# Four buffers for the exponentials instead of three, and the buffers rearranged to hold the fourth

**Trace summary.** How to read it: one execution, slowest core, us unless ns; L and a number is a source line. 1 busy time by engine, 2 the same in 40 slices (tenths; PEclk the granted TensorE clock), 3 DMA queues, 4 the chain that set the end, 5 groups by cost and what they waited for, 6 DMA issues and landing times. The chain is left out here.

```text
span 937.1 us, 21120 instructions
## 1 busy us (share of the span) xinstructions
PE 854.3 (91%) x7504; PEld 501.8 (54%) x7504; DVE 785.9 (84%) x1467; ACT 727.3 (78%) x964; POOL 398.0 (42%) x831
## 2 busy tenths in 40 slices
PE   6866777899999999999999999999999999999998
PEld 5743553445555555555555555555555555555565
DVE  4978999888989898898989898988898989889621
ACT  3665898787879787888888887888887979888722
POOL 3974552333444342534343343333443435243452
PEclk9986997799999999999999999999999999999999
DMA  6695999999999999999999999999999999999900
GB/s 189 181 226 106 183 198 167 170 179 164 180 181 180 184 178 189 176 182 184 182 175 183 184 184 182 172 187 181 187 178 173 191 184 176 177 173 181 183 9 12
DMA packets 580762, 160.43 MB, mean 171 GB/s; under 512 B 559664, under 2 KB 579632, under 8 KB 580656
## 3 DMA queue, kind: packets, MB, share of 16 engines
q1 hardware_dynamic: 576000, 151.85, 94.2%
q10 hardware_dynamic: 4656, 7.22, 2.6%
HBM read 14.30 MB, written 2.10 MB: 17 GB/s over the span
## 5 line engine op out<-in xcount | busy, mean ns | idle before, releaser
L651 ACT ACTIVATE ints<-kept,bias,s_all 128x2048 uint16<-128x2048 f32 x171 | 357.8, 2093 | 85.4 <-DMA turns<-ints 42.1
L801 DVE CUSTOM_DVE_ANT_0 kept<-X,zero,mx 128x1024 f32<-128x1024 f32 x256 | 327.6, 1280 | 42.2 <-DVE mx L801 30.0
L801 DVE CUSTOM_DVE_ANT_0 kept<-X,zero 128x1024 f32<-128x1024 f32 x256 | 311.5, 1217 | 24.7 <-ACT ints L651 15.0
L525 POOL TENSOR_SCALAR bias<-mx,nsq_all 128x1 f32<-128x1 f32 x256 | 69.3, 271 | 419.2 <-DVE mx L801 410.0
L1014 PE MATMUL X<-k_cols,q_cols 64*128 64x512 bf16 x512 | 203.3, 398 | 26.6 <-DVE mx L801 18.3
L1014 PE MATMUL X<-k_cols,q_swap 64*128 64x512 bf16 x512 | 203.3, 398 | 21.8 <-DVE mx L801 20.1
L651 ACT ACTIVATE early<-kept,bias,s_all 128x2048 uint16<-128x2048 f32 x85 | 177.9, 2093 | 38.8 <-POOL bias L525 25.0
L1141 PE MATMUL OB<-d_w,h_both 128*128 128x256 f32 (+1 forms) x544 | 153.5, 400 | 0.0
L1108 PE MATMUL FU<-gu_w,xn_t 128*128 128x352 f32 x384 | 137.2, 480 | 2.2 <-DVE h_both L891 2.1
L1054 PEld LDWEIGHTS OB<-v_rows,turns 128*128 128x128 f16 x2736 | 91.6, 96 | 87.3 <-issue 86.7
L1100 PE MATMUL FG<-gu_w,xn_t 128*128 128x352 f32 x384 | 138.0, 482 | 0.0
(11 more groups left out here) (139 smaller groups left out, 912.1 us busy)
## 6 DMA issues: line engine op xcount, KB each, us to landing
turns<-ints SPq DMA_TRANSPOSE x342, 3.3
k_cols<-kept SPq DMA_DIRECT2D x16, 256.0 KB, 5.1
q_swap<-q_cols SPq DMA_DIRECT2D x32, 128.0 KB, 2.7
early<-early SPq DMA_TRANSPOSE x170, 3.3
gu_w<-in_w_gate ACTq DMA_DIRECT2D x4, 528.0 KB, 5.5
gu_w<-in_w_up ACTq DMA_DIRECT2D x4, 528.0 KB, 6.2
xr<-in_ctx SPq DMA_DIRECT2D x16, 128.0 KB, 3.8
h_both<-in_x ACTq DMA_DIRECT2D x4, 512.0 KB, 5.0
```

Of the source, the lines that this page charges most:

```text
L525: pool.tensor_scalar(bias[:, U % 4:U % 4 + 1], mx[:, U % 4, 1:2], nsq_all[:, U // HEADS, U % HEADS:U % HEADS + 1], LN255, ALU.mult, ALU.ad ...
L651: act.activation(E[U % EXPS][:, :], S[U % 2], ACT.Exp, bias=bias[:, U % 4:U % 4 + 1], scale=s_all[:, t, s:s + 1], accum_out=acc_all[:, t, ...
L801: dve.tensor_tensor_reduce(out=S[U % 2][:, HALF * half:HALF * (half + 1)], in0=X[half][:, :], in1=zero[:, :].broadcast_to([P, HALF]), scal ...
```

**Timings so far.**

- time, median of 3 runs: 941.07 us (939.65 to 943.84)
- profiled execution: 938.94 us, span 937.1 us
- PE busy: 854.3 us (91%)
- DVE busy: 785.9 us (84%)
- ACT busy: 727.3 us (78%), of it 357.8 + 177.9 us in 256 exps of 2093 ns
- exps of ScalarE: the first starts at 78.4 us, the last at 883.5 us
- POOL busy: 398.0 us (42%)
- mean granted TensorE clock: 0.965
- transposes: 512, median 3.3 us from issue to landing

**Reference program.**

```python
def reference(x, ctx_2048, g_xattn, g_ffn, ...):
    def xattn(x, cond, Wq, bq, Wkv, bkv, Wp, bp):            # C = 256, 16 heads of 16
        q = (x @ Wq + bq).reshape(1, B * N, H, hd)
        kv = (cond @ Wkv + bkv).reshape(1, -1, 2, H, hd)      # all 2048 rows attend to all 2048
        ...
        q = _fq_sym(q * scale, axis=-1)                       # round(x / s) * s, s = max|x| / 127
        k = _fq_sym(k, axis=-1)
        v = _fq_sym(v, axis=2)
        attn = jax.nn.softmax(jnp.einsum('bhqd,bhkd->bhqk', q, k), axis=-1)
        attn = _fq_unsigned(attn, axis=-1)                    # round(x / s) * s, s = max / 255
        return jnp.einsum('bhqk,bhkd->bhqd', attn, v) ... @ Wp + bp
    def ffn(h):                                               # 8 experts of 176, top 2, and a shared one of 704
        for e in range(E):
            gate, up = split(h @ gate_up_proj[e].T)
            out = out + (silu(gate) * up @ down_proj[e].T) * combine[:, e:e + 1]
        return out + sigmoid(h @ shared_gate_w.T) * shared(h)
    x = x + tanh(g_xattn[0]) * xattn(layernorm(x), ctx_2048, ...)
    x = x + tanh(g_ffn[0]) * ffn(layernorm(x), ...)
    return x
```

**Patch.** A fourth exp buffer `late` of 4 KB per partition is added and EXPS becomes 4, so that the exp of unit U waits for the transposes of unit U-4. To hold it, `nsq_all` (minus the q steps) takes the half of `s_all` where the k steps stood, `acc_all` (the sums of exps) keeps two tiles instead of 16, and the residual ring, `xn2` and the staging `qf` of the queries share one tensor `rows`. The turned slots stay six.

```diff
--- before.py
+++ after.py
@@ -45,7 +45,7 @@
 ROUND = 1.5 * 2.0 ** 23
 K_LAG = 5
 SLOTS = 6
-EXPS = 3
+EXPS = 4
 INT_UNIT = 2.0 ** 24
 LN_EPS = 1e-5
 Q_SCALE = 1.0 / math.sqrt(HD)
@@ -79,8 +79,8 @@
         q_swap = [sb(f"q_swap{i}", [P, PAIRS, P], BF16) for i in range(2)]
         v_rows = sb("v_rows", [P, KT, C], BF16)
         s_all = sb("s_all", [P, TILES, 2 * HEADS], F32)
-        nsq_all = sb("nsq_all", [P, TILES, HEADS], F32)
-        acc_all = sb("acc_all", [P, TILES, HEADS], F32)
+        nsq_all = s_all[:, :, HEADS:2 * HEADS]
+        acc_all = sb("acc_all", [P, 2, HEADS], F32)
         gu_w = sb("gu_w", [P, CH, 2, FEATS], F32)
 
         d_w = sb("d_w", [P, BLOCKS, C], F32)
@@ -114,14 +114,16 @@
 
         ints = sb("ints", [P, 2, TOKENS], U16)
         E = [ints[:, i, :] for i in range(2)]
-        E += [early[:, 0:4 * C].bitcast(U16)]
+        late = sb("late", [P, TOKENS], U16)
+        E += [early[:, 0:4 * C].bitcast(U16), late[:, :]]
         turns = sb("turns", [P, 4, KTH, P], F16)
         PT = [turns[:, i, :, :] for i in range(4)]
         PT += [early[:, 2 * C * i:2 * C * (i + 1)].bitcast(F16).rearrange("p (k n) -> p k n", k=KTH) for i in (2, 3)]
-        xr = sb("xr", [P, XRING, C], F32)
+        rows = sb("rows", [P, XRING + 1, C], F32)
+        xr = rows[:, 0:XRING, :]
         att = sb("att", [P, C], F32)
         att_t = sb("att_t", [P, C], F32)
-        xn2 = sb("xn2", [P, C], F32)
+        xn2 = rows[:, XRING, :]
         xn2_t = sb("xn2_t", [P, C], F32)
         gates_sb = sb("gates_sb", [P, 3 * CHUNK], F32)
         th = gates_sb[:, 0:CHUNK]
@@ -131,7 +133,7 @@
         w_qs = gates_sb[:, 0:2 * C].rearrange("p (m n) -> p m n", m=CH)
         b_qs = gates_sb[:, 2 * C:3 * C]
         ctx_tile = [xr[:, u, :] for u in range(XRING)]
-        qf = sb("qf", [P, 2, C], F32)
+        qf = rows[:, 3:5, :]
         xq_t = xn2_t
         carve = carver(turns[:, :, :, :].rearrange("p i k n -> p (i k n)").bitcast(F32))
         turned = [carve(C) for _ in range(2)]
@@ -155,7 +157,7 @@
         q_amax = carve(2 * HEADS)
         q_rstep = carve(2 * HEADS)
         q_pad = [sb("q_pad", [P, HEADS, 4, HD], BF16)[:, :, :, :],
-                 xr[:, 2:4, :].rearrange("p u c -> p (u c)").bitcast(BF16).rearrange(
+                 xr[:, 1:3, :].rearrange("p u c -> p (u c)").bitcast(BF16).rearrange(
                      "p (h r d) -> p h r d", h=HEADS, r=4)]
         v_ch = d_w[:, 0:TILES, :].rearrange("p b c -> p (b c)").rearrange("p (m n) -> p m n", m=CH)
         v_amax = sb("v_amax", [P, CH], F32)
@@ -451,7 +453,7 @@
                 tiles = q_group(g)
                 a, w = tiles[0], len(tiles)
                 pool.wait_ge(s_qm, g + 1)
-                heads = qf[:, 0:w, :].rearrange("p t (h d) -> p (t h) d", h=HEADS)
+                heads = qf[:, 2 - w:2, :].rearrange("p t (h d) -> p (t h) d", h=HEADS)
                 chain.inc(pool.tensor_scalar(nsq_all[:, a:a + w, :], s_all[:, a:a + w, 0:HEADS], -1.0, None, ALU.mult))
                 pool.tensor_tensor(heads, heads,
                                    q_rstep[:, 0:w * HEADS].unsqueeze(2).broadcast_to([P, w * HEADS, HD]),
@@ -649,7 +651,7 @@
                         turn = 2 * (U - EXPS) + half
                         act.wait_ge(s_tr[turn % SLOTS], 16 * (turn // SLOTS + 1))
                 act.activation(E[U % EXPS][:, :], S[U % 2], ACT.Exp, bias=bias[:, U % 4:U % 4 + 1],
-                               scale=s_all[:, t, s:s + 1], accum_out=acc_all[:, t, s:s + 1]).then_inc(s_ex, 1)
+                               scale=s_all[:, t, s:s + 1], accum_out=acc_all[:, t % 2, s:s + 1]).then_inc(s_ex, 1)
 
             def copy_att(n):
                 act.wait_ge(s_at, n + 1)
@@ -773,13 +775,13 @@
                 dve.wait_ge(s_qpj, tiles[-1] + 1)
                 wait(dve, s_qp, a)
                 bank = FU if g else FT
-                dve.tensor_tensor(qf[:, 0:w, :], bank[:, 0:w * C].rearrange("p (t c) -> p t c", t=w),
+                dve.tensor_tensor(qf[:, 2 - w:2, :], bank[:, 0:w * C].rearrange("p (t c) -> p t c", t=w),
                                   b_qs.unsqueeze(1).broadcast_to([P, w, C]), ALU.add).then_inc(s_qb, 1)
                 dve.wait_ge(s_qb, g + 1)
                 wait(dve, s_qr, g)
                 step = s_all[:, a:a + w, 0:HEADS]
                 chain.step(dve.tensor_reduce(q_amax[:, 0:w * HEADS],
-                                             qf[:, 0:w, :].rearrange("p t (h d) -> p (t h) d", h=HEADS), axis=AX.X,
+                                             qf[:, 2 - w:2, :].rearrange("p t (h d) -> p (t h) d", h=HEADS), axis=AX.X,
                                              op=ALU.max, apply_absolute_value=True))
                 chain.step(dve.tensor_scalar(step, q_amax[:, 0:w * HEADS].rearrange("p (t h) -> p t h", t=w),
                                              1.0 / 127.0, 1e-8, ALU.mult, ALU.max))
@@ -788,7 +790,7 @@
             def round_q(n):
                 dve.wait_ge(s_qr, (n + 1) // 2 + 1)
                 wait(dve, s_qt, n - 1)
-                heads = qf[:, (n + 1) % 2 if n else 0, :].rearrange("p (h d) -> p h d", h=HEADS)
+                heads = qf[:, 1 if n in (0, TILES - 1) else (n + 1) % 2, :].rearrange("p (h d) -> p h d", h=HEADS)
                 dve.tensor_scalar(q_pad[n % 2][:, :, 0:3, :], heads.unsqueeze(2).broadcast_to([P, HEADS, 3, HD]),
                                   ROUND, -ROUND, ALU.add, ALU.add).then_inc(s_qp, 1)
 
@@ -839,7 +841,7 @@
             def invert_sums(n):
 
                 dve.wait_ge(s_ex, HEADS * (n + 1))
-                chain.inc(dve.reciprocal(rinv, acc_all[:, n, :]))
+                chain.inc(dve.reciprocal(rinv, acc_all[:, n % 2, :]))
 
             def normalise_att(n):
 
```

**Effect.** The edit hardly moved the run time (-0.45%).

The kernel took 935.52 us (median of 20 runs, 929.24 to 938.12) against 937.93 us for the kernel before on the same chips (20 runs): a ratio of 0.9955 with an interval of 0.994 to 0.997. That is 2.8 to 5.6 us less, 4.2 us in the middle. The two medians alone lie 2.4 us apart, so the sign of the gain is surer than its size. The profiled execution took 935.66 us.

A forecast was written before the change was run, and what follows sets the result against it. The prediction took no engine alone to set the pace in attention, with PE and DVE driving each other. From 941 us it took 11 (exp waits) and 3 (gate products), added 4 (new waits): 931 us, range 920 to 940.

The forecast's parts named there:

- The direction: Whole kernel: faster by over 0.5% with chance 0.68, within 0.5% 0.27, slower by over 0.5% 0.05.
- the first step: ScalarE's exps in the attention stage: nearly all of the 54.7 us of waits for transposes to land should go.
- the layout is neutral: Rearranged memory: shared rows and shorter sums add no waits that the author sees, since each old owner is done well before.
- nearly all of ScalarE's waits for landings: Exps in attention: 54.7 us in 55 waits; one more period of about 3.16 us covers the longest, 2.6 us.
- The 11 us: VectorE in attention, held from overwriting kept scores by late exps: about 11 of 17.7 us of waits would go.
- The two thirds: Share of VectorE's 17.7 us of waits for exps said to follow a late landing, the rest a late bias.
- The sum: Whole kernel: 941 - 11 - 3 + 4 = 931 us.
- The 3 us: VectorE's 22.5 us of waits for gate products: 3 us less, as late exps hold up gate copies on ScalarE.
- the 4 us: New waits elsewhere: some 4 us come back because the transposes are no earlier than before.
- the way to a slower kernel: TensorE's product with v: late transposes stop it and delay score matmuls, 945 us; no separate chance given.
- the likeliest case: Whole kernel: 931 us, with only some 4 us coming back as new waits; faster by over 0.5% had chance 0.68.
- The reason I gave for it: Sync queue: held by the six turned slots, which free only as TensorE multiplies by v, so transposes are no earlier.

**Why the prediction was right in its direction and forecast too much.**

**Main cause of the outcome.** The fourth exp buffer took waits off the exps, but the transposes behind them could not come sooner, because the one queue that issues them was already full. Of the 700 us from 180 to 880 us the sync queue was idle, in gaps of over 0.2 us, for 6.8 us before the change and for 3.5 us after it; the rest went into issues of 1.36 us each in the mean, two a unit of some 3.1 us, and the steps of 0.1 us between them. So the exps ran ahead, the first transpose of a unit was issued 3.9 us after the end of its exp instead of 1.3 us, and the matmul that reads the transposes waited in the place of the exp: 17.1 us where it had been 0.2 us. The kernel got 0.45% faster (935.5 us). With one transpose a unit instead of two, which leaves half of the exps out of the result, the queue had 364.5 us of idle gaps, nothing waited for a landing in exps or product, and the kernel took 925.0 us (ratio 0.986). With two transposes a unit of half the size, the queue had 24.9 us of idle gaps, nothing waited either, and it took 924.1 us (ratio 0.983); there three exp buffers took 924.8 us, as good as four.

**The direction and the first step held.** That the layout is neutral held: with the new memory and three buffers the ratio was 0.9996. That nearly all of ScalarE's waits for landings would go held only in part: 38.0 of 54.7 us went and 16.7 us stayed.

**The 11 us that were to come off VectorE's waits for exps held in size,** with 13.0 us (17.7 to 4.7 us). The two thirds from which I had the 11 us were a guess: of the idle time before the exps 54.7 of 121.0 us followed a landing, 45%, which would have given 8 us. The sum was 10 us less, from 941 to 931 us; measured were 4.2 us less, by the ratio of 0.9955 (medians 937.93 and 935.52 us). The kernel before had been timed at 941.07 us in 3 runs, and 20 runs put it 3 us lower, so the forecast time stood nearer to the measured one than its gain did to the measured gain; that part of the agreement is luck.

**The 3 us that I added for the gate products, which were to come from earlier copies of the gate on ScalarE, did not come:** VectorE waited 22.4 us for them after 22.5 us, though GpSimd's own wait for ScalarE's copy of the gate (`gates_sb`) fell from 35.5 to 18.6 us. That shows that the idle time of GpSimd there was slack.

**The step that failed is the 4 us that were to come back as new waits elsewhere; it was mis-sized, and measures 11.5 us.** VectorE waited 6.7 us more for scores, 2.8 us more for the routing logits and 2.0 us more for the output projection, all three results of TensorE, which works in order and now stood at the product with v for 17.1 us, with no matmul running for 8.7 us of them. That these three waits come from that stop is read from the order of TensorE's work; no run separates them. With four buffers the time between VectorE's units fell by 0.48 us at one place of a tile and rose by 0.35 us at two places behind it. I had named this wait as the way to a slower kernel, 945 us, and should have put more of it into the likeliest case.

**The reason I gave for it was wrong.** I had said that transposes are no earlier because the sync queue is held by the six turned slots, from a row that puts 322.3 us of its waits down to TensorE's product. The queue was not idle in that time: its releasers are inferred, and the starts and durations of its issues leave 6.8 us of gaps in 700 us. After the change every slot had been free for at least 1.2 us, and for 3.7 us in the median, when its transpose was issued (units 32 to 249). With eight slots the kernel took 934.0 us, ratio 0.9952, the same. The forecast took the sync queue for something that waits, where it was the thing that is waited for, and so too little of the exps' lead came back in its sum.

**What the DMA engines have to do with it.** Their packets took 1.08 of their time at 182 GB/s before the change and 1.07 at 184 GB/s after it, which looks full as well. But a transpose of full size was issued in a median of 1.23 us and landed after 3.0 us when the engines' share was 0.54, against 1.29 and 3.3 us at 1.07. So halving the load on the engines took only some 0.05 us off an issue and 0.3 us off a landing; the issue is long without it. That the engines as such set the pace is not shown.

The Trainium skill, in "DMA: Bandwidth & Descriptors", section "Latency and other measured facts", gives an effective 261 GB/s for DMA transposes with a non-contiguous middle dimension, and 350 to 400 GB/s for contiguous ones. By the skill's 261 GB/s the engines would have had some 30% to spare at 184 GB/s (184 / 261 = 0.70, an estimate from that page). The 184 GB/s of this case's trace are near what the one queue issued: 262,144 bytes in 1.29 + 0.09 us are 190 GB/s. Single slices of 0.325 us reach 292 GB/s. No run here measured the ceiling of the engines, so the trace neither confirms nor refutes the skill's figures.

**Left open.** Halved transposes shorten the issue by 0.065 us in the mean, shorten the landing from 3.3 to 2.4 us and halve the load on the engines, all at once. How much of the 924.1 us belongs to each is not shown. A run that shortens the issue alone, or lengthens the latency alone, was not made.

**What to carry to other kernels.**

Before adding a buffer in front of a DMA, lay the starts and durations of the issues of its queue side by side: if each starts where the one before it ended, a buffer only moves the wait to the next reader, and what helps is fewer or shorter issues. Do not take a row of waits of that queue for idle time before the gaps say so, nor a share of about 1 of the DMA engines for their limit before a run with less load shows that issue and landing get much shorter. Ask for the reader behind the one that waits today; if that is an in-order engine at 96% with other results queued behind it, most of what is gained comes back there. To tell full engines, a shallow ring and a full issuing queue apart, change the bytes, the number of issues and the depth of the ring each by itself, and read the idle gaps of the queue in each run: here halving the bytes also made the mean issue 5% shorter.

**What the runs showed of the hardware.**

A DMA transpose of half the size (128 x 512 of two bytes instead of 128 x 1024) takes the sync queue almost as long to issue, a median of 1.217 for 1.287 us, but lands after 2.4 instead of 3.3 us. Twice the size in one instruction thus costs the queue 6% more. The engines' rate in the full stream is not even. A view of the DMA from 500 to 513 us in the kernel after, 40 slices of 0.325 us:

```profile
GB/s 195 224 199 292 290 145 89 272 38 3 9 9 247 272 243 215 180 181 211 214 191 136 216 198 199 148 223 217 195 137 191 213 211 163 170 214 209 185 148 269
```

About half of the slices lie between 180 and 220 GB/s, and at 502.6 us there is a stretch of four slices, 1.3 us, with next to nothing, though transposes had been issued. From 180 to 880 us there are some 52 stretches of at least 0.75 us below 70 GB/s before the change, most of them 11 to 16 us apart and 62 us together, and some 50 and 64 us after it (counted from the start times and sizes of the packets in slices of 0.25 us). They go with long issues: 46 of the transposes issued in these 700 us after the change held the sync queue for 1.6 us or more, a median of 14.6 us apart, and 42 of the 50 stretches overlap one of them, where some 10 would by chance. With transposes of half the size there are 41 such issues, so they do not come from full engines. What makes them is not known; no run was aimed at it. With some 200 GB/s between them the stretches account for the mean of 180 GB/s.
